# A comparison over 2560 columns in the two edge walks, made in five operations of 512 columns

### What does this kernel compute?

```python
def gat_conv(x, W, a_src, a_dst, bias, src, dst, heads, out_ch, concat):
    n = x.shape[0]
    h = (x @ W).reshape(n, heads, out_ch)
    al_s = jnp.einsum('nhc,hc->nh', h, a_src)
    al_d = jnp.einsum('nhc,hc->nh', h, a_dst)
    logits = jax.nn.leaky_relu(al_s[src] + al_d[dst], NEG_SLOPE)
    m = jax.lax.stop_gradient(jax.ops.segment_max(logits, dst, num_segments=n))
    e = jnp.exp(logits - m[dst])
    denom = jax.ops.segment_sum(e, dst, num_segments=n)
    alpha = e / denom[dst]
    msg = h[src] * alpha[:, :, None]
    out = jax.ops.segment_sum(msg, dst, num_segments=n)
    ...
```

### Which lines change?

The comparison in `hits_turned` covers the same tile with five operations of 512 columns each, in order. The semaphore is raised by the last of them.

```diff
                 def hits_turned(n, i, r):
                     dve.wait_ge(place_in, (n + 1) * 16)
-                    nc.vector.tensor_scalar(hitT[:, :], hitT[:, :], k["node"][0:W, 0:1], None, ALU.is_equal).then_inc(hitT_ready, 1)
+                    part = CT * P // 5
+                    for q in range(5):
+                        of = hitT[:, q * part:(q + 1) * part]
+                        last = nc.vector.tensor_scalar(of, of, k["node"][0:W, 0:1], None, ALU.is_equal)
+                    last.then_inc(hitT_ready, 1)
```

### What did one profiled run look like?

How to read it: one execution, slowest core, us unless ns; L and a number is a source line. 1 busy time by engine, 2 the same in 40 slices (tenths; PEclk the granted TensorE clock), 3 DMA queues, 4 the chain that set the end, 5 groups by cost and what they waited for, 6 DMA issues and landing times. The chain is left out here.

```text
span 5651.8 us, 82730 instructions
## 1 busy us (share of the span) xinstructions
PE 4335.7 (77%) x21069; PEld 3336.5 (59%) x21069; DVE 3078.8 (54%) x8587; ACT 3010.0 (53%) x10079; POOL 3660.6 (65%) x3778
## 2 busy tenths in 40 slices
PE   7588888888888888775766667666565656899998
PEld 4466666666666666553444444444444435788887
DVE  5477777777777777654545545454454548211111
ACT  2677777777777777674545455453333334122221
POOL 0577777777777777457777777777777762344443
PEclk9789899999999998897778777787777775999999
DMA  5788878888888888435455444444556547443332
GB/s 188 236 242 242 243 234 244 241 243 241 243 243 244 240 243 238 144 119 145 138 143 143 138 144 138 143 140 140 170 159 171 159 119 238 143 129 129 127 127 74
DMA packets 427478, 1021.41 MB, mean 181 GB/s; under 512 B 115224, under 2 KB 207632, under 8 KB 426758
## 3 DMA queue, kind: packets, MB, share of 16 engines
q0 software_dynamic: 229312, 718.64, 44.4%
q1 hardware_dynamic: 197142, 296.44, 15.7%
q10 hardware_dynamic: 560, 1.05, 0.1%
HBM read 952.23 MB, written 65.48 MB: 180 GB/s over the span
## 5 line engine op out<-in xcount | busy, mean ns | idle before, releaser
L871 POOL DMA_INDIRECT walk_ring<-s_h,walk_index x3320 | 3200.0, 964 | 1169.5 <-issue 936.7
L1047 PE MATMUL walk_pM<-walk_ring,walk_hit 128*128 128x262 f32 (+1 forms) x9960 | 2776.8, 431 | 29.6 <-DVE acc L1275 18.0
L1047 PEld LDWEIGHTS walk_pM<-walk_ring,walk_hit 128*128 128x128 f32 x9960 | 2024.2, 211 | 449.9 <-issue 73.5
L906 ACT ACTIVATE walk_ring<-walk_ring 128x128 f32<-128x128 f32 (+1 forms) x6640 | 2134.3, 414 | 5.4
L1277 DVE TENSOR_TENSOR acc<-walk_pM,acc 128x520 f32 (+1 forms) x1494 | 834.3, 558 | 584.9 <-PE walk_pM L1047 564.4
L886 ACT ACTIVATE walk_ring<-walk_gap 128x40 f32<-128x40 f32 (+1 forms) x249 | 54.1, 259 | 1664.9 <-DVE walk_gap L1239 1664.9
L951 PE MATMUL walk_pC<-all_ident,walk_best 128*84 128x128 f32 (+1 forms) x166 | 61.7, 372 | 1032.2 <-DVE walk_best L1195 1032.2
L951 PEld LDWEIGHTS walk_pC<-all_ident,walk_best 128*84 128x84 f32 (+1 forms) x166 | 20.5, 124 | 1094.6 <-issue 1094.6
L1244 DVE TENSOR_TENSOR walk_hit<-walk_pK,walk_meta 128x512 f32<-128x512 f32 x830 | 561.1, 676 | 11.8
L2075 ACT ACTIVATE expert_hT<-expert_pH,expert_b 128x256 f32<-128x256 f32 x448 | 188.1, 471 | 594.7 <-PE expert_pH L2126 594.7
L1195 DVE TENSOR_TENSOR walk_best<-walk_ring,walk_dt 128x40 f32<-128x40 f32 (+1 forms) x249 | 47.1, 217 | 735.3 <-DMA walk_ring<-s_h,walk_index 735.2
(11 more groups left out here) (320 smaller groups left out, 4030.1 us busy)
## 6 DMA issues: line engine op xcount, KB each, us to landing
walk_hitT<-s_places SPq DMA_DIRECT2D x166, 640.0 KB, 5.5
expert_w<-in_fw_dram SPq DMA_DIRECT2D x56, 1024.0 KB, 5.4
walk_ring<-s_h,walk_index POOLq DMA_INDIRECT x3320
walk_xk<-s_xT SPq DMA_DIRECT2D x98, 128.0 KB, 4.3
down<-in_fw_dram SPq DMA_DIRECT2D x8, 1024.0 KB, 11.8
s_h<-first_h_out SPq DMA_DIRECT2D x7, 1056.0 KB, 4.3
finish_rows<-s_h SPq DMA_DIRECT2D x7, 1056.0 KB, 6.2
walk_resets<-s_resets SPq DMA_DIRECT2D x82, 84.0 KB
```

What stands on the lines that cost most here:

```text
L871: pool.indirect_dma_start(ring[:, r % RS, t, :], None, table, bass.IndirectOffsetOnAxis(ap=index[:, r % TS, t:t + 1], axis=0)).then_inc(ro ...
L906: last = nc.scalar.activation(row, row, ACT.Copy, scale=ring[:, r % RS, t, at + FH:at + FH + 1])
L1047: last = nc.tensor.matmul(pM[:, b, a, 0:WIDE], hit[:, (r * CGROUPS + g) % HBUF, t % GROUP, :], ring[:, r % RS, t, a * HALF_ROW:a * HALF_RO ...
```

### What were the times without the change?

| | before |
|---|---|
| time, median of 3 runs | 5659.02 us (5653.44 to 5663.86) |
| the profiled execution's own time | 5653.59 us |
| its span | 5651.8 us |
| granted TensorE clock, mean | 0.858 |
| TensorE (matmul) busy | 4335.7 us, 77% |
| GpSimd busy | 3660.6 us, 65% |
| VectorE busy | 3078.8 us, 54% |
| ScalarE busy | 3010.0 us, 53% |

### Faster or slower?

Change in run time: -0.73%.

| | before | after |
|---|---|---|
| time, median of 6 runs each | 5657.66 us (5653.44 to 5663.86) | 5617.89 us (5608.54 to 5621.22) |
| ratio to before, 95% interval | | 0.9927 [0.9914, 0.9940] |
| profiled execution's span | 5651.8 us | 5611.0 us |
| granted TensorE clock, mean | 0.858 | 0.869 |

What follows compares the result with a forecast made beforehand. The prediction took GpSimd's issue of gathers to bound the first walk. Of at most about 68 us (53 and 15), half, less a few us for TensorE waits, gave 30 us gained: 5630 us, between 5592 and 5674 us.

Steps and rivals of the forecast that it cites:

- The main cause: Beside the comparison: VectorE holds something GpSimd needs for the whole operation; five operations should let GpSimd in between.
- GpSimd's issue bounds the first walk: First walk: GpSimd's issue of gathers sets the pace, 1660 of them over 2129.9 us, one every 1.284 us.
- What can come back: Gathers beside the comparison: at most 53 us in the first walk and 15 us in the second, about 68 us.
- The second walk's 0.18 us a comparison: Second walk: a gather takes 1.13 us, 0.18 us too long; over 83 chunks that is 15 us.
- Half of it comes back: Both walks: half of the 68 us returns, less a few us for TensorE waits, 30 us gained.
- A piece was taken to last about 0.2 us: Comparison in five operations: GpSimd waits for one piece, about 0.2 us, rather than up to 0.88 us.
- A gather ends about 0.9 us after the comparison: A gather starting inside the comparison's 0.88 us takes 1.48 us and ends about 0.9 us after the comparison lets go.
- A few us are given back: Taken off the half of 68 us: a few us, because TensorE, close behind, is waited for more often.
- VectorE pays about half of at most 0.6 us a chunk: VectorE, each chunk: at most four further fixed costs of 0.15 us, probably half since neighbours overlap; counted as nothing.
- The way to the other side: Five operations follow so closely that GpSimd never gets in; hold grows some 0.3 us, kernel about 50 us later, 5709 us.

### Why was the prediction right, and which sizes were off?

The forecast was 5630 us with a range from 5592 to 5674 us; the kernel took 5617.89 us, 39.8 us less than before.

The main cause is the one forecast: while VectorE runs the comparison in its fast form (one tensor against one number for each partition), GpSimd cannot get on with a gather, the indirect DMA that it issues for each tile, and five short operations let it in between. A gather starts 1.25 us after the one ahead of it where nothing disturbs it; what goes beyond that is called lost here. Beside the comparisons GpSimd lost 71.4 us before and 19.9 us after. Three runs show that it is the length of a single fast operation. With the comparison written as an operation on two tensors, the second in PSUM, it took 2.81 instead of 0.88 us, the loss fell to 11.9 us, all but 1 us of it idle gaps that every form has, no gather beside it took over 1.00 us, and the kernel took 5597.65 us. With one operation stretched to 1.75 us by walking every second column, the loss rose by 0.78 and 0.86 us a comparison in the two walks, about the 0.87 us that it was longer, and the kernel took 5806.07 us. With one operation and another of 0.68 us behind it, so that VectorE was as late as with five pieces, nothing was gained: 5660.04 us.

The Trainium skill's page "SBUF — State Buffer", section "Who interferes with whom", says that a VectorE operation in a two-port mode locks a port pair shared with GpSimd for the whole instruction, and that the other fully blocks. The trace agrees as far as it goes: a gather that began in a comparison of 1.76 us took 2.31 us instead of 0.95. No run shows that the comparison runs in that mode, or which port it was. To begin first did not spare a gather: one that began 0.13 us ahead of such a comparison took 2.01 us.

Point by point:

- GpSimd's issue bounds the first walk: right. It bounds the second as well, where the gain was larger (from first to last gather the two walks became 41.2 us shorter, the second 23.6 us of it).
- What can come back, estimated at 53 us in the first walk and 15 us in the second, 68 us: the sum came near the 71.4 us that were lost beside comparisons, but by luck, since its parts were off in opposite ways (43.8 and 27.6 us). In the first walk all idle time that the profile puts down to nothing ("issue") was taken for the fixed gap; 452.9 us are 21.5 us more than 1438 times 0.30 us. More than half of that lay ahead of one gather in some of the chunks, and such gaps were there in every form of the comparison. What the gathers beside a comparison lasted too long was 30.1 us in that walk and 27.1 us in the second. The second walk's 0.18 us a comparison was read from a single gather. The mean over its 83 comparisons was 0.33 us, because the comparison meets the gathers at changing moments.
- Half of it comes back: this is the term that was mis-sized. 51.5 of 71.4 us came back, 72%; of the gathers' extra duration alone it was 50.4 of 57.2 us, 88%. A piece was taken to last about 0.2 us and lasted 0.35 us, so it is not shorter pieces that made up the difference.
- A gather ends about 0.9 us after the comparison: by the rows that were read it is 0.82 us after the comparison's end. The 0.9 us holds from the start of VectorE's next operation, 0.09 us before that end.
- A few us are given back because TensorE, close behind, is waited for more often: the sign was right; in the first walk 10.9 us more were lost away from the comparisons, 9.2 us of them at waits for TensorE.
- VectorE pays about half of at most 0.6 us a chunk, and this counts for nothing: it paid the whole 0.6 us, 99.6 us of busy time over 166 comparisons, 0.60 us each. That it counts for little held, though not for nothing: with one operation and 0.68 us of other work behind it the kernel was about 6 us slower.
- The way to the other side, five operations so close together that GpSimd never gets in: it did not happen. The comparison now lasts 1.5 instead of 0.88 us, yet the 209 gathers that began in it took a median of 0.95 us, against 1.47 us before.

### What carries over to other kernels?

Where GpSimd issues indirect DMAs without slack, look in the timeline for gathers that last longer than the median, and for the VectorE operation beside each of them. If the delay ends with that operation, what GpSimd pays grows with its length. Cutting it into pieces lets GpSimd in at the cost of a fixed time for each piece, here 0.15 us of VectorE's time for each further one. A form that does not keep GpSimd out can be better still though it runs three times as long, as long as VectorE has the slack: here 5597.65 us with one operation of 2.81 us on two tensors, the second in PSUM, against 5617.89 us with five of 0.35 us.

### What did the runs show of the hardware?

- A gather seems to need what the comparison holds twice, near its start and near its end. In the kernel before, lengthened gathers (over 1.06 us) that began within a comparison (88) ended a median of 0.90 us after VectorE's next instruction had started; lengthened ones that had begun shortly ahead of it (51) ended 0.20 us after. With one operation stretched to 1.75 us by walking every second column the same medians were 0.89 us (100) and 0.23 us (58). That these are two separate uses is read from the times and was not tested.
- The comparison in its fast form has a fixed cost. The medians of 0.347 us for 512 columns, 0.548 us for 1280 and 0.881 us for 2560 lie on one line, 0.21 us and 0.26 ns a column. The Trainium skill's page "VectorE: DVE Perf Modes", section on the TRN2 errata, states a fixed extra time for each instruction that reads SBUF, paid once for each tile; the three medians agree with a fixed part, without telling what it is made of.
- With the comparison written on two tensors, the second in PSUM, TensorE waited 125.9 us for VectorE's scaling of rows in the first walk, and the clock granted to TensorE there (from 300 to 2300 us) averaged 0.97, against 0.91 before; both averages lie between the two levels of 1.2 and 2.4 GHz. Its matmuls were busy less, 1679.5 against 1707.9 us in that stretch, and GpSimd waited less for TensorE (46.3 us in 131 waits against 76.8 us in 221 in the first walk, the usual 0.30 us of each included). Whether the clock helped there was not separated. It is not what gave the gain of the change: with one fast operation and 0.68 us of other work behind it the same stretch had 0.93, as after the change, and the kernel was no faster than before.
